# Attention scores' column terms by dot products for four tiles instead of two, and early relus over 768 columns of two rows instead of 512 of three

### Which function is being tuned?

```python
h = relu(layernorm(x))
mi, mj = h @ W[:, :256].T, h @ W[:, 256:].T
deg = a.sum(axis=1)                                  # a: the 1024x1024 adjacency
x = x + deg[:, None] * (mi + b) + a @ mj             # first layer
h = relu(layernorm(x))
hh = h @ W1                                          # 256 -> 128
s, n = hh @ a1[0], hh @ a1[1]                        # one number for each node
e = leaky_relu(s[:, None] + n[None, :], 0.2) + -1e9 * (1 - a)
x = x + concat([softmax(e) @ hh, hh], axis=-1)       # x: (8, 1024, 256)
```

### What was edited?

n of tiles 4 to 7 comes from dot products on VectorE, that of 4 and 5 while tile 7's products run. n of six tiles is spread ahead of tile 7's last two products, and then ScalarE makes the relu of 768 columns of rows 0 and 1; row 2's is made whole, later. TensorE spreads the last two after both early relus. The mask of row tile 3 is made on ScalarE in place of VectorE. Two waits are filled with other counts of filler matmuls (3 and 6 become 6 and 2), the copy of the last h2T comes after row 0's scoring, and row 2's scoring between the two halves of row 0's pT copy.

```diff
-EARLY_ROWS = 3
+EARLY_ROWS = 2
-DIRECT = 2
+DIRECT = 4
-ACT_MASKS = {4: 0, 5: 1}
-DVE_MASKS = {4: 2, 5: 3}
+ACT_MASKS = {4: 0, 5: 1, 6: 3}
+DVE_MASKS = {4: 2}
...
-    halves = [slice(0, N // 2), slice(N // 2, N)]
-    EARLY = T // 2
+    EARLY = T - 2
+    pieces = [slice(0, EARLY * P), slice(EARLY * P, N)]
...
             def leaky(t, cols=slice(0, N)):
-                act.wait_ge(n_spread, EARLY if cols.stop < N else T)
+                act.wait_ge(n_spread, cols.stop // P)
...
                 if t == T - 1:
-                    leaky(0, halves[0])
-                    leaky(1, halves[0])
+                    leaky(0, pieces[0])
+                    leaky(1, pieces[0])
...
             hi2(T - 2)
             hh_copy(T - 3)
-            leaky(2, halves[0])
-            leaky(0, halves[1])
-            leaky(1, halves[1])
+            leaky(0, pieces[1])
+            leaky(1, pieces[1])
...
                 if t < T - 2:
-                    leaky(t + 2, slice(N // 2 if t + 2 < EARLY_ROWS else 0, N))
+                    leaky(t + 2)
...
             def dot_n(t):
-                dve.wait_ge(xn_ready[1], t - COUNTED_FROM + 1)
+                if t < COUNTED_FROM:
+                    dve.wait_ge(xn2_pool, t + 1)
+                else:
+                    dve.wait_ge(xn_ready[1], t - COUNTED_FROM + 1)
...
                 center2(t)
-                if t == T - 1:
+                if t < T - 1:
+                    for first in range(DIRECT_FROM, t):
+                        dot_n(first)
+                    for first in range(DIRECT_FROM, t):
+                        scale_n(first)
+                else:
                     scale_n(t - 1)
                 dot_n(t)
...
             first_scores(0)
+            first_scores(1)
             hi2_last()
-            first_scores(1)
             scores(1)
             for t in range(DVE_FROM, T):
                 hh_copy(t)
             copy_pT(0, slice(0, T // 2))
+            scores(2)
             copy_pT(0, slice(T // 2, T))
-            scores(2)
             copy_pT(1)
...
                 for j in range(T):
-                    if between and j == T // 2:
+                    if between and j == T - 1:
                         between()
...
+                if t == T // 2:
+                    pe.wait_ge(wa_row_ready, 1)
                 if t == EARLY:
-                    pe.wait_ge(wa_row_ready, 1)
+                    pe.wait_ge(leaky_ready, EARLY_ROWS)
...
             attention_rows(T - 3)
-            spread_n(T - 4)
             attention_rows(T - 2)
             transpose2(T - 1)
-            spread_n(T - 3)
-            for t in range(DIRECT_FROM, T):
+            for t in range(EARLY, T):
                 spread_n(t)
-            keep_warm(single[0][:], 3)
+            keep_warm(single[0][:], 6)
             attention_rows(T - 1)
...
-            keep_warm(single[0][:], 6)
+            keep_warm(single[0][:], 2)
```

More of the change, by code:

```diff
@@ L596, in first_scores @@
                     dve.sem_inc(dve_passed)
-                    score_rows(0, halves[0], FAR, neg_max_part[:]).then_inc(part_scores, 1)
+                    score_rows(0, pieces[0], FAR, neg_max_part[:]).then_inc(part_scores, 1)
                 else:
@@ L600, in first_scores @@
                     dve.sem_inc(dve_passed)
-                    score_rows(0, halves[1], neg_max_part[:], neg_max[:, 0:1]).then_inc(scores_ready, 1)
+                    score_rows(0, pieces[1], neg_max_part[:], neg_max[:, 0:1]).then_inc(scores_ready, 1)
             def scores(t):
```

### What does the profiler show before the change?

One profiled execution on the slowest core, in us unless ns is written; L12 is line 12 of the kernel. 1 busy time (PEld: TensorE's weight loads), 2 busy tenths in 40 slices (PEclk: granted clock), 3 DMA queues, 4 the chain that ended last, 5 costly groups with the idle time before them and its releaser, 6 DMA issues.

```text
span 71.9 us, 1411 instructions; the slowest of 8 cores (70.6 to 71.9 us)
## 1 busy us (share of the span) xinstructions
PE 65.1 (91%) x464; PEld 55.8 (78%) x464; DVE 51.1 (71%) x138; ACT 47.7 (66%) x85; POOL 32.5 (45%) x56
## 2 busy tenths in 40 slices
PE   3984999999999999967999998969999999999960
PEld 1323768786899999947999993459899999999950
DVE  1029999986525997837699487988999999995310
ACT  3405438599599917199995786797997998763000
POOL 1005215399753399998929630390551342240000
PEclk9999999999999999999999999999999999999999
DMA  0699989999999999999830000000000120300331
GB/s 1 123 321 245 257 296 269 294 319 344 317 358 267 344 308 301 319 305 344 321 148 25 0 0 0 0 5 0 0 0 9 68 78 0 145 1 33 116 114 42
DMA packets 4184, 11.57 MB, mean 161 GB/s; under 512 B 464, under 2 KB 976, under 8 KB 4176
## 3 DMA queue, kind: packets, MB, share of 16 engines
q1 hardware_dynamic: 4032, 11.41, 51.0%
q10 hardware_dynamic: 144, 0.07, 0.5%
HBM read 10.42 MB, written 1.05 MB: 160 GB/s over the span
## 4 chain that ended last, share of the span: by engine, by line
PE 38%; DMA 28%; SPq 12%; issue 7%; DVE 6%; ACT 4%; POOL 1%; DVEq 0%; POOLq 0%
DMA mask_raw<-in_adj 28%; PE single L873 17%; PE pair L671 9%; SPq L206 7%; PE single L760 4%; PE single L759 4%; PE pair L666 2%; DVE adj_t_raw L590 2%; SPq L197 2%; DVE adj_t_raw L616 2%; SPq L208 1%; ACT adjT L315 1%; SPq L201 1%; PE n_bc L795 1%; ACT adj_t_raw L364 1%
## 5 line engine op out<-in xcount | busy, mean ns | idle before, releaser
L759 PE MATMUL single<-mj_hi,adjT 128*128 128x258 f32 (+1 forms) x64 | 16.3, 294 | 0.0
L873 PE MATMUL single<-hh,adj_t_raw 128*128 128x128 f32 x128 | 15.7, 276 | 0.3 <-DVE adj_t_raw L616 0.3
L760 PE MATMUL single<-mj_lo,adjT 128*128 128x256 f32 x64 | 15.6, 281 | 0.0
L873 PEld LDWEIGHTS single<-hh,adj_t_raw 128*128 128x128 f32 x128 | 14.9, 192 | 0.6 <-DVE adj_t_raw L616 0.6
L759 PEld LDWEIGHTS single<-mj_hi,adjT 128*128 128x128 f32 x64 | 12.1, 189 | 0.2
L760 PEld LDWEIGHTS single<-mj_lo,adjT 128*128 128x128 f32 x64 | 12.1, 189 | 0.0
L404 ACT ACTIVATE adj_t_raw<-adj_t_raw,neg_max 128x1024 f32<-128x1024 f32 x8 | 9.2, 1146 | 2.4 <-DVE neg_max L590 2.4
L364 ACT ACTIVATE adj_t_raw<-n_bc,hh 128x512 f32<-128x512 f32 (+1 forms) x11 | 9.4, 875 | 1.6 <-PE n_bc L795 1.6
L273 POOL TENSOR_SCALAR xn<-xs,moments 128x256 f32<-128x256 f32 x6 | 7.8, 1296 | 4.0 <-DVE moments L431 4.0
L590 DVE CUSTOM_DVE_ANT_0 adj_t_raw<-adj_t_raw,mask_raw 128x1024 f32<-128x1024 f32 (+1 forms) x8 | 9.4, 1179 | 0.1
L427 DVE BATCH_NORM_STATS2 stats<-xs 128x6 f32<-128x256 f32 x16 | 6.5, 422 | 4.1 <-DMA xs<-in_front 3.8
(11 more groups left out here) (76 smaller groups left out, 103.9 us busy)
## 6 DMA issues: line engine op xcount, KB each, us to landing
adj_t_raw<-in_adj_t SPq DMA_DIRECT2D x8, 512.0 KB, 14.0
mask_raw<-in_adj SPq DMA_DIRECT2D x8, 512.0 KB, 20.1
out<-xs SPq DMA_DIRECT2D x3, 256.0 KB, 2.3
xs<-in_front SPq DMA_DIRECT2D x2, 256.0 KB, 5.1
wl_raw<-in_front SPq DMA_DIRECT2D x2, 256.0 KB, 4.9
xs<-in_front SPq DMA_DIRECT2D x1, 512.0 KB, 7.3
small<-in_front SPq DMA_DIRECT2D x1, 384.0 KB, 8.2
out<-xs SPq DMA_DIRECT2D x1, 128.0 KB, 1.9
```

Of the source, the lines that this page charges most:

```text
L759: nc.tensor.matmul(bank[:, 0:width], w, mj_hi[:, j, 0:width], start=j == 0, stop=False)
L760: ins = nc.tensor.matmul(bank[:, 0:D], w, mj_lo[:, j, :], start=False, stop=j == T - 1)
L873: ins = nc.tensor.matmul(o_bank[t % O_BANKS][:, 0:H], pT[t % 2][:, j, :], hh[:, j, 0:H], start=j == 0, stop=j == T - 1)
```

### How fast was the old version?

| | before |
|---|---|
| median of 2 runs | 73.27 us (73.13 to 73.42) |
| the profiled execution | 73.75 us, span 71.9 us |
| spans of the eight cores | 70.6 to 71.9 us |
| busy: PE, DVE, ACT, POOL | 65.1, 51.1, 47.7, 32.5 us |
| granted clock of TensorE, mean of a core | 0.997 to 1.000 |

### Did it help?

Change in run time: +0.6%.

The changed kernel takes 74.11 us (median of 35 runs, 73.53 to 75.23), the kernel before, run beside it, 73.54 us (median of 34 runs, 73.07 to 75.29). The ratio is 1.006, 95% interval 1.0038 to 1.0081: slower by 0.3 to 0.6 us, well inside 2%.

What follows compares the result with a forecast made beforehand. The prediction took the kernel as bound by the hand-over from the last tile's products to the softmax rows: 0.25 + 0.5 - 0.5 + 0.1 gives 0.35 us slower, 73.6 us, 8 in 10 between 73.0 and 74.4.

Steps and rivals of the forecast that it cites:

- the last term: Second half of row 0's pT copy on VectorE, now behind row 2's scoring: claimed to add 0.1 us.
- The early relus would start at about 41.0 instead of 40.00 us: ScalarE's early relus: TensorE waits for the added dot products, so start about 41.0 us, 768 wide, about 0.88 us each.
- The h2T copy would slide from 41.16 to 42.8 us: ScalarE's copy behind the early relus: about 42.8 us; some 2.1 us of work hangs on it, second relu piece at 44.9.
- The first exponential near 45.9 us, plus 0.25 us: Start of the softmax rows: second relu piece and scoring about 0.45 us each, exponential near 45.9 instead of 45.67 us.
- Row 2's relu, no longer half done early, plus 0.5 us on ScalarE: Third row's relu on ScalarE, no longer half done early: claimed to add 0.5 us.
- 0.50 us in which ScalarE had waited for scores: ScalarE's wait for VectorE's scores ahead of the third exponential: claimed to offset 0.50 us.
- Only a shift of the third row's exponential reaches the end: From about 51 us TensorE alone sets the pace, so only a shift of that exponential, at 50.12 us, counts.
- The other side: Rival: dots fit inside products, relus near 40.3 us, h2T copy slides 0.9, shorter pieces win 0.5, time about 72.8 us.
- The sum: Whole kernel: 0.25 + 0.5 - 0.5 and 0.1 us, claimed 0.35 us slower.

### Why was the prediction right: ScalarE's order carried it, one step came right by another cause, and the last term was too small?

The prediction was 73.6 us, slightly slower, range 73.0 to 74.4. Measured were 74.11 us and a ratio of 1.006 (1.0038 to 1.0081). The direction was right, and so was the path from the early relus to the first exponential. One term was too small by a factor of two and more.

The main cause of the outcome is twofold. The times that show it run from the start of ScalarE's copy of hh of tile 3, the last step that the change leaves in its place, to the end of the last result: 31.20 us before and 31.78 us after the change. First, the wider early relus of both rows stand on ScalarE ahead of the h2T copy that the last tiles wait for: with the copies put between the two relus and nothing else changed, the stretch fell to 31.41 us. Second, row 2's scoring on VectorE now falls on a mask on GpSimd, takes 1.82 instead of 1.22 us, and stands ahead of the second half of row 0's pT copy, which row 0's products need. With that half copied ahead of the scoring again the stretch fell from 31.78 to 31.52 us, with both edits to 31.14 us.

- **The early relus would start at about 41.0 instead of 40.00 us, since TensorE waits for two more dot products, and take 0.88 us each.** The numbers are right, 40.97 us, and 1.69 us for two; the reason is not, and the start came right by luck. Of the delay 0.72 us come from the place of the spreads, ahead of the last two products instead of the last eight, and 0.30 us from two more spreads and a wait between them. That wait, the only one that the dot products can have made, is 0.13 us at most (an estimate: the weight loads of the two start at 40.36 and 40.60 us, those before them 0.11 us apart). With the spreads in the middle and the relus 512 wide again, and all four dot products kept, the relus started where they had before the change, 1.33 us behind the hh copy.
- **The h2T copy would slide from 41.16 to 42.8 us, and the second relu piece would come 2.1 us behind it.** Right within 0.25 us: 42.55 us, and 44.71 us for the piece, 2.16 us later.
- **The first exponential near 45.9 us, plus 0.25 us.** Right: 45.93 us, in the stretch plus 0.31 us. With early relus 512 wide again it was back at its old place, 7.00 us behind the hh copy.
- **Row 2's relu, no longer half done early, plus 0.5 us on ScalarE, against 0.50 us in which ScalarE had waited for scores.** Right as a sum: from the first exponential to the third it is 4.45 us before and 4.46 us after. It is right partly by luck. The relu cost 0.43 us more (1.10 against 0.67 us). With GpSimd's last three masks made a row later the same distance is 4.28 us, so the whole relu cost less than the wait that it filled, and the scoring's stretching took the difference back.
- **Only a shift of the third row's exponential reaches the end, and 0.1 us for the late pT copy.** This step failed, the term by its size. The third exponential came 0.32 us late and the end 0.58 us: row 2's transposes were held until 52.00 us by row 0's products, which had waited for the copy. With the copy ahead of row 2's scoring again the end came 0.26 us earlier. The prediction gives no working for its 0.1 us, and none of its steps has the scoring take longer. That the longer scoring is the cause is shown by the run with the three masks a row later: with VectorE's new order kept, the scoring took 1.22 us and the end came 0.46 us earlier, so the new order alone costs nothing.
- **The other side: if the dot products fit inside the products, the relus start near 40.3 us and the time is 72.8 us.** The dot products did fit but for 0.13 us or less, and still the relus started at 40.97 us, by the place of the spreads. Nor was there so much to win: with the copies between the relus and the old copy order the h2T copy slid by 0.67 instead of 0.9 us, and the stretch was 0.06 us shorter than before the change.

The sum was 0.35 us, and the stretch measured 0.58 us. The missing 0.23 us is mostly the last term (0.26 instead of 0.1 us) and the first exponential (0.31 instead of 0.25 us). The rest of the distance between 73.6 and 74.11 us is the level of the kernel before: the prediction started from a median of 73.27 us over 2 runs, and over 34 runs it is 73.54 us.

The overlap itself: the scoring reads two things that lie in SBUF, a row and its mask, and GpSimd's mask reads SBUF too. After the change the scoring starts at 48.52 us, while a mask of 1.04 us that started at 48.23 us is under way, and it ends at 50.34 us, 1.07 us behind the end of the mask. Alone it takes 1.22 us, so that no more than 0.15 us of it was done during the overlap. The Trainium skill has this as a rule in "SBUF — State Buffer", section "Who interferes with whom": a VectorE instruction with two inputs in SBUF contends with a GpSimd instruction that reads SBUF. The Trainium skill's same page, in the section "Summary: rules for kernel authors", adds that the second one to issue blocks fully until the first finishes. The traces agree but for those 0.15 us.

### What carries over to other kernels?

Work pulled forward onto an engine's queue is paid for by what stands behind it there: look which small copy the other engines wait for next, and put the large piece after it, or between two such copies. When an order on VectorE changes, look at where GpSimd's work then falls: two engines that passed each other by 0.17 us collided after the change, and the longer instruction stood on the path. Look also for the place of an early step among the products: six products later cost the early relus 0.72 us, the two dot products 0.13 us at most. And where whole times scatter more than the effect, find a stretch of the trace that begins behind the scatter. Here one profile of each kernel, measured so, resolved 0.06 us.

### What did the runs show of the hardware that was not expected?

The tail of the program is nearly free of chance. From one instruction to the end, more than 31 us with five engines handing over to each other, the eight cores of a kernel agree within 0.03 us, while the start of that stretch lies anywhere within 1.3 us (before) or 1.5 us (after) on the cores of one execution.

The hold-up between VectorE and GpSimd is nearly as long as the overlap, and it goes both ways. A scoring takes 1.22 us alone. One that started 0.75 us ahead of a mask's end took 0.60 us longer, one that started 0.36 us ahead of it 0.22 us longer (the kernel before, below), one at 0.23 us 0.08 us longer (row 3's in the changed kernel, 1.30 us), and one at 0.16 us, with the copy order put back, nothing. So all but about 0.15 us of the overlap is lost each time, an estimate from these four.

```profile
50.40 1.04 POOL L260 TENSOR_SCALAR mask_raw<-mask_raw 128x1024 f32<-128x1024 int32 x1 [1.72 <-DVE neg_max L590]
...
51.08 1.44 DVE L590 CUSTOM_DVE_ANT_0 adj_t_raw<-adj_t_raw,mask_raw 128x1024 f32<-128x1024 f32 x1
```

GpSimd's mask takes 1.04 us alone. Row 4's mask in the changed kernel starts while VectorE's scoring of row 1 runs, from 46.14 to 47.36 us, and takes 1.86 us, and hardly less with the other masks made later (1.84 us):

```profile
46.41 1.86 POOL L260 TENSOR_SCALAR mask_raw<-mask_raw 128x1024 f32<-128x1024 int32 x1 [2.89 <-DVE neg_max L597]
```
